# Routing of tokens to experts done in small pieces beside each causal attention group

**Trace summary.** One profiled execution on the slowest core, in us unless ns is written; L12 is line 12 of the kernel. 1 busy time (PEld: TensorE's weight loads), 2 busy tenths in 40 slices (PEclk: granted clock), 3 DMA queues, 4 the chain that ended last, 5 costly groups with the idle time before them and its releaser, 6 DMA issues.

```text
span 1128.1 us, 21988 instructions
## 1 busy us (share of the span) xinstructions
PE 934.3 (83%) x7210; PEld 713.2 (63%) x7210; DVE 665.4 (59%) x3058; ACT 673.0 (60%) x1339; POOL 464.4 (41%) x508
## 2 busy tenths in 40 slices
PE   1234888879888979999999999946999999999996
PEld 1222555556555556666666666535888888889896
DVE  1344889879887766676766656374433434433332
ACT  2013888877888877887787778435443443443431
POOL 6666465444000110223222212213476676676654
PEclk7565999999999969999999998655999999999999
DMA  7233232232011100011011012143473455474352
GB/s 196 42 59 54 58 66 38 50 60 37 19 29 24 35 2 1 2 34 34 2 34 34 4 32 62 34 82 34 88 110 68 89 110 75 78 114 74 53 56 28
DMA packets 64259, 59.23 MB, mean 53 GB/s; under 512 B 17534, under 2 KB 55328, under 8 KB 64160
## 3 DMA queue, kind: packets, MB, share of 16 engines
q0 software_dynamic: 26112, 27.89, 18.0%
q1 hardware_dynamic: 38048, 30.12, 10.3%
HBM read 35.28 MB, written 16.39 MB: 46 GB/s over the span
## 4 chain that ended last, share of the span: by engine, by line
PE 55%; DVE 14%; ACT 11%; issue 7%; POOL 6%; DMA 4%; SPq 2%; ACTq 0%; POOLq 0%; DVEq 0%
PE ps_scores L724 13%; PE ps_ring L716 9%; PE ps_ring L965 7%; PE ps_ring L724 6%; POOL got L547 4%; PE ps_scores L965 4%; PE ps_scores L839 4%; ACT square L1061 3%; PE ps_ctx L856 3%; PE ps_scores L842 3%; SPq L458 2%; DVE probs L1329 2%; DMA got<-place_rows,id_now 2%; PE ps_ring L796 1%; ACT prob_t L1054 1%
## 5 line engine op out<-in xcount | busy, mean ns | idle before, releaser
L598 POOL DMA_INDIRECT out<-z_t,slots_now x80 | 135.3, 1692 | 102.1 <-DVE z_t L1624 83.0
L1168 ACT ACTIVATE probs<-ps_scores,fc_bias 128x512 f32<-128x512 f32 (+1 forms) x144 | 88.3, 617 | 146.9 <-PE ps_scores L724 143.7
L1054 ACT ACTIVATE prob_t<-ps_ring 128x512 f32<-128x512 f32 x192 | 113.8, 595 | 34.9 <-PE ps_ring L716 32.9
L716 PE MATMUL ps_ring<-ident,probs 128*128 128x128 f32 x768 | 127.8, 292 | 5.6 <-DVE x_hi L1222 2.5
L1061 ACT ACTIVATE square<-ps_scores 128x1024 f32<-128x1024 f32 x96 | 98.3, 1024 | 45.5 <-PE ps_scores L839 44.3
L1329 DVE CUSTOM_DVE_ANT_0 probs<-ps_scores,causal 128x128 f32<-128x128 f32 x384 | 88.8, 286 | 58.4 <-PE ps_scores L842 58.0
L1077 ACT ACTIVATE probs<-probs,neg_max 128x128 f32<-128x128 f32 x384 | 120.7, 395 | 3.6 <-DVE neg_max L1329 3.6
L965 PE MATMUL ps_ring<-work,probs 128*128 128x192 f32 x672 | 115.9, 328 | 5.6 <-ACT probs L1168 5.4
L1323 DVE CUSTOM_DVE_ANT_0 probs<-square 128x128 f32<-128x128 f32 x384 | 89.0, 286 | 46.2 <-ACT square L1061 43.1
L965 PEld LDWEIGHTS ps_ring<-work,probs 128*128 128x128 f32 x672 | 109.2, 190 | 9.4 <-issue 9.4
L724 PE MATMUL ps_scores<-x_hi,fc_hi 128*128 128x512 f32 (+1 forms) x288 | 105.1, 370 | 7.4 <-DVE x_hi L1608 4.8
(11 more groups left out here) (211 smaller groups left out, 2207.3 us busy)
## 6 DMA issues: line engine op xcount, KB each, us to landing
k<-k_signed SPq DMA_DIRECT2D x192, 32.0 KB
work<-pj_w SPq DMA_DIRECT2D x8, 576.0 KB, 4.4
token_in<-xin SPq DMA_DIRECT2D x8, 384.0 KB, 3.5
out<-resid SPq DMA_DIRECT2D x8, 384.0 KB, 4.3
vals<-fc_w SPq DMA_DIRECT2D x8, 384.0 KB, 3.4
vals<-fc_w SPq DMA_DIRECT2D x16, 192.0 KB, 4.2
out<-z_t,slots_now POOLq DMA_INDIRECT x80, 3.6
token_in<-xin SPq DMA_DIRECT2D x8, 128.0 KB, 4.3
```

The costliest lines, as they stand in the source:

```text
L598: gp.indirect_dma_start(out[:, :], bass.IndirectOffsetOnAxis(slots_now[:, u, 1, t:t + 1], 0), slot_y[:, o, :], None, compute_op=ALU.add).t ...
L716: return pe.transpose(dst, src, ident[0:n, 0:n])
L1054: sc.activation(prob_t[:, s % 2, :, :], src.rearrange("p (h q) -> p h q", h=4), ACT.Exp if p is mag else ACT.Copy).then_inc(ring_free[i], 1)
L1168: sc.activation(hidden[:, c % 2, f_, 0:128 * nt], ps_scores[:, i, 0:128 * nt], ACT.Gelu, bias=fc_bias[:, e, f_:f_ + 1]).then_inc(gelu_done ...
```

**Old kernel.**

| | us |
|---|---|
| median of 3 runs | 1126.58 (1125.38 to 1136.05) |
| the profiled execution's own time | 1129.93 |
| its span | 1128.1 |
| PE / ACT / DVE / POOL busy in the span | 934.3 / 673.0 / 665.4 / 464.4 |
| mean granted TensorE clock | 0.908 of full speed |
| routing in the chain | 745.5 to 775.8 |

**Task.**

```python
cap = int(math.floor(K * TRAIN_CAPACITY * N / E))       # 1280 slots for each expert
logits = (x @ w_g).reshape(N, E)
_, topk_idx = jax.lax.top_k(logits, K)                  # K = 2
hot = jax.nn.one_hot(topk_idx, E, dtype=jnp.int32)
sel = hot.sum(axis=1) > 0
router_probs = jax.nn.softmax(jnp.where(sel, logits, NEG_INF), axis=-1)
exp_mask = hot.transpose(1, 0, 2)
exp_rank = jnp.cumsum(exp_mask.reshape(K * N, E), axis=0) - 1
exp_rank = exp_rank.reshape(K, N, E)
exp_mask = exp_mask * (exp_rank < cap).astype(jnp.int32)
exp_rank = jnp.sum(exp_mask * exp_rank, axis=-1)
exp_weights = exp_mask.astype(x.dtype) * router_probs[None]
...
h = jax.nn.gelu(jnp.einsum('ecd,edf->ecf', xb, fc_w) + fc_b, approximate=False)
out = jnp.einsum('ecf,efd->ecd', h, pj_w) + pj_b
y = jnp.einsum('nec,ecd->nd', cb_weight, out)
```

**Modification.** Routing is cut by causal group (the last one by pairs of sequences) and each step of it is a piece of one slot of the pass that follows. Ranks and the map of slots become two more fills of the ring. The counts of earlier groups are carried in an extra row of `hots`, and the map is summed in SBUF (`slot_map`) group by group, with the token's number in two bfloat16 parts. Second choices are placed from an expert's last slot downwards, so that no total of the first choices is needed for them; those that fall on slots used by first choices are dropped at the end (`used`). Weights are stored with each group. The first expert's weights are rounded in four quarters, over four slots. The last group's steps stand one slot later than before.

```diff
-SPLIT_SLOT = 4
+SPLIT_SLOT = 3
...
-LAST_LAGS = {"ctx": 4, "ctxT": 5, "out": 7, "scale": 7, "norm": 9, "zT": 10, "keep": 11, "logits": 12}
+LAST_LAGS = {"ctx": 5, "ctxT": 6, "out": 8, "scale": 8, "norm": 10, "zT": 11, "keep": 11, "logits": 13}
...
+LAST = 2 * GROUPS - 1
+BATCHES = lambda number: ((0, 2), (2, 4)) if number == LAST else ((0, 4),)
+ROUTE = {"rank": 1, "slots": 2, "low": 3, "high": 4, "parts": 5, "weights": 6, "map": 7}
+LAST_ROUTE = ({"rank": 2, "slots": 4, "low": 4, "high": 5, "parts": 5, "weights": 5},
+              {"rank": 1, "slots": 1, "low": 1, "high": 1, "parts": 1, "weights": 2, "map": 2})
+def route_due(number, at):
+    some = []
+    for b, (first, end) in enumerate(BATCHES(number)):
+        lags = LAST_ROUTE[b] if number == LAST else ROUTE
+        some += [(what, b) for what, lag in lags.items() if at == lags_of(number)["logits"] + 3 * (end - 1) + lag]
+    return some
...
+    fills += [f for f in route_due(number, at - STEPS) if f[0] in ("rank", "map")]
...
+            def store_weights(g):
+                sp.wait_ge(weights_made, g + 1)
+                rows_ = token_in[bass.ds(GROUP * 128 * g, GROUP * 128), 256:ROW].rearrange("(t p) k -> p t k", p=128)
+                with nc.allow_non_contiguous_dma(reason="two weights a row"):
+                    sp.dma_start(rows_, weight[:, bass.ds(GROUP * g, GROUP), :]).then_inc(weights_stored, 16)
...
                 store_rows(g)
+                store_weights(g)
...
+                elif kind == "rank":
+                    first, end = BATCHES(number)[s]
+                    width = TOPK * EXPERTS
+                    pe.wait_ge(hot_ready, batch_no(number, s))
+                    tiles = lambda a, b: dst[:, width * (a - first):width * (b - first)]
+                    pe.matmul(tiles(first, end), below[:, :], hots[:, 1 + first:1 + end, :], start=True, stop=False,
+                              skip_group_check=True)
+                    for t in range(-1, end - 1):
+                        to = max(t + 1, first)
+                        last = pe.matmul(tiles(to, end), ones_b[:, :],
+                                         hots[:, 1 + t:2 + t, :].to_broadcast([128, end - to, width]),
+                                         start=False, stop=(t == end - 2), skip_group_check=True)
+                    if number == LAST and end == GROUP:
+                        for t in range(1 + GROUP):
+                            last = pe.matmul(dst[:, 256:256 + width], ones_b[:, :], hots[:, t, :],
+                                             start=(t == 0), stop=(t == GROUP), skip_group_check=True)
+                elif kind == "map":
+                    pe.wait_ge(lows_made, batch_no(number, s))
+                    pe.wait_ge(parts_made, batch_no(number, s))
+                    for k in range(TOPK):
+                        for t in range(GROUP):
+                            last = pe.matmul(dst[:, 2 * HIGH * k:2 * HIGH * (k + 1)], low_hot[:, TOPK * t + k, :],
+                                             high_part[:, TOPK * t + k, :, :], start=(t == 0), stop=(t == GROUP - 1),
+                                             skip_group_check=True)
...
-            pe.wait_ge(hot_ready, 1)
-            hots = hot[:, :, :].rearrange("p t e -> p (t e)")
-            pe.matmul(ps_scores[:, 0, :], below[:, :], hots, start=True, stop=True)
-            pe.matmul(ps_scores[:, 1, :], ones_b[:, :], hots, start=True, stop=True).then_inc(ranked, 1)
-            chunks = TOPK * SEQS // PAIRS_AT_ONCE
-            for q in range(chunks):
-                pe.wait_ge(hots_made, q + 1)
-                k, at = divmod(q, chunks // TOPK)
-                for j in range(PAIRS_AT_ONCE):
-                    last = pe.matmul(ps_scores[:, 2 + k, 0:HIGH], low_hot[:, q % HOT_RING, j, :],
-                                     high_hot[:, q % HOT_RING, j, :], start=(at == 0 and j == 0),
-                                     stop=(at == chunks // TOPK - 1 and j == PAIRS_AT_ONCE - 1))
-                last.then_inc(hots_used, 1)
...
+                if kind == "rank":
+                    now, pairs, tt = tiles_of(number, s)
+                    act.wait_ge(gap_ready, batch_no(number, s))
+                    sc.activation(gap[:, 1, tt], gap[:, 0, tt], ACT.Exp).then_inc(gap_exp, 1)
...
+            def first_weights_high(quarter):
+                act.wait_ge(raw_loaded, 48)
+                c, some = quarter // 2, slice(FF // 2 * (quarter % 2), FF // 2 * (quarter % 2) + FF // 2)
+                sc.activation(fc_hi[:, 0, c, some], raw_fc[:, c, some], ACT.Copy).then_inc(first_high, 1)
...
-                    if (p, slot) == (2 * GROUPS, SPLIT_SLOT):
-                        expert_weights_high(0, 0)
+                    if p == 2 * GROUPS and 0 <= slot - SPLIT_SLOT < 4:
+                        first_weights_high(slot - SPLIT_SLOT)
...
-            act.wait_ge(gap_ready, 1)
-            sc.activation(gap[:, 1, :], gap[:, 0, :], ACT.Exp).then_inc(gap_exp, 1)
-            for q in range(TOPK * SEQS // PAIRS_AT_ONCE):
-                act.wait_ge(ones_made, q + 1)
-                for j in range(PAIRS_AT_ONCE):
-                    c = PAIRS_AT_ONCE * q + j
-                    last = sc.activation(high_hot[:, q % HOT_RING, j, :], high_one[:, q % HOT_RING, j, :], ACT.Copy,
-                                         scale=token_no[:, c:c + 1])
-                last.then_inc(hots_made, 1)
...
+                elif kind == "rank":
+                    dve.wait_ge(ring_full[i], n + 1)
+                    take_ranks(number, s, free, n, src)
+                elif kind == "map":
+                    dve.wait_ge(ring_full[i], n + 1)
+                    if number > GROUPS:
+                        dve.wait_ge(map_added, number - GROUPS)
+                    ve.tensor_tensor(slot_map, src[:, 0:TOPK * 2 * HIGH].rearrange("p (k a n) -> p k a n", k=TOPK, a=2),
+                                     slot_map, ALU.add).then_inc(map_added, 1)
+                    dve.wait_ge(map_added, number - GROUPS + 1)
+                    dve.sem_inc(free, 1)
...
+                    for b, (first, end) in enumerate(BATCHES(number)):
+                        if s == end - 1:
+                            mark_choices(number, b)
...
+            def split_first_weights(quarter):
+                dve.wait_ge(first_high, quarter + 1)
+                c, some = quarter // 2, slice(FF // 2 * (quarter % 2), FF // 2 * (quarter % 2) + FF // 2)
+                last = ve.tensor_tensor(fc_lo[:, 0, c, some], raw_fc[:, c, some], f(fc_hi[:, 0, c, some]), ALU.subtract)
+                if quarter == 3:
+                    last.then_inc(raw_split, 1)
...
+            def mark_choices(no, b):
+                done = batch_no(no, b)
+                now, pairs, tt = tiles_of(no, b)
+                dve.wait_ge(cau.named("ordered"), tt.stop)
+                ve.tensor_tensor(gap[:, 0, tt], best[:, tt, 1], best[:, tt, 0], ALU.subtract).then_inc(gap_ready, 1)
+                ve.tensor_copy(chosen[:, now, :], best_at[:, tt, 0:TOPK]).then_inc(chosen_made, 1)
+                dve.wait_ge(number_made, 1)
+                dve.wait_ge(chosen_made, done)
+                pick = chosen[:, :, :].rearrange("p t k -> p (t k)")[:, pairs]
+                n_pairs = pairs.stop - pairs.start
+                ve.tensor_tensor(hots[:, 1 + now.start:1 + now.stop, :].rearrange("p t (k e) -> p (t k) e", e=EXPERTS),
+                                 number[:, 0:EXPERTS].unsqueeze(1).to_broadcast([128, n_pairs, EXPERTS]),
+                                 pick.unsqueeze(2).to_broadcast([128, n_pairs, EXPERTS]),
+                                 ALU.is_equal).then_inc(hot_ready, 1)
+            def take_ranks(no, b, free, n, src):
+                done = batch_no(no, b)
+                now, pairs, tt = tiles_of(no, b)
+                nt, width = now.stop - now.start, TOPK * EXPERTS
+                dve.wait_ge(hot_ready, done)
+                if no == LAST and now.stop == GROUP:
+                    ve.tensor_tensor(used[:, :].rearrange("p (e n) -> p e n", e=EXPERTS),
+                                     in_expert.unsqueeze(1).to_broadcast([128, EXPERTS, CAP_TILES]),
+                                     src[:, 256:256 + EXPERTS].unsqueeze(2).to_broadcast([128, EXPERTS, CAP_TILES]),
+                                     ALU.is_ge)
+                ve.tensor_tensor(rank_hot[:, pairs, :].rearrange("p (t k) e -> p t (k e)", k=TOPK),
+                                 src[:, 0:nt * width].rearrange("p (t w) -> p t w", w=width),
+                                 hots[:, 1 + now.start:1 + now.stop, :], ALU.mult).then_inc(free, 1)
+                if no < LAST:
+                    with nc.allow_low_precision(reason="counts below 33"):
+                        ve.tensor_reduce(hot_sum[:, :], hots[:, :, :].rearrange("p t w -> p w t"), AX.X, ALU.add
+                                         ).then_inc(sums_made, 1)
+                dve.wait_ge(free, n + 2)
```

(164 more changed lines are left out.)

52 lines of the change are left out of this document (14 added, 38 removed).

**Estimate beforehand.** The prediction took routing in the tail as all on the chain and TensorE as nearly full in the causal stage (37.2 of 40 us). Sum: 1126.6 - 20 + 14 = 1120.6, say 1121 us; range 1107 to 1136.

**Effect.** New time over old: 1.0099, so slower.

The changed kernel took 1138.68 us (median of 4 runs, 1137.33 to 1139.05), the kernel before 1125.98 (4 runs, 1123.26 to 1136.05): ratio 1.0099, 95% interval 1.0061 to 1.0138. It is slower by 1%, and the time lies above the range that was given. The profiled executions have spans of 1136.5 and 1128.1 us. The one of the kernel before took 1129.93 us, 3.95 above its median, so the spans differ by 8.4 us where the medians differ by 12.7.

What follows compares the result with a forecast made beforehand.

Steps and rivals of the forecast that it cites:

- The gain: Tail, routing start to first gather: 31.4 us shrinks to 12 to 13, about 18.5 saved; with rounding 20 us.
- the rounding of weights in quarters: In the drain: rounding in quarters stops holding VectorE and ScalarE up, about 1.5 us more saved.
- the store of the last weights: Tail: weights are written behind the map and their store must land before the gather, 3.5 us more.
- VectorE's added work: Causal stage, slots 8 to 15: about 7.3 us more per group on VectorE, which works 28.8 of 40.
- the small steps: VectorE, per group: the rest of 7.3 us after comparisons of 1.1 and 0.7 and parts of 1.3.
- What is absorbed: Causal stage: VectorE's added work is partly absorbed, the rest stalls TensorE: 1 us in each of seven passes.
- The strongest way to the other side: Causal stage: hardly anything absorbed, each pass grows 4 us; 28 - 20, 1135 us; slower by over 1%: 0.14.
- TensorE's added products: Causal stage: thirteen added short products per group, about 1 us, count fully since TensorE works 37.2 of 40 us.
- the experts: Expert stage after the routing: keeps its length.
- the account: Causal stage, narrowed pieces: VectorE's work in nearly full slots stalls TensorE; narrowing gives stage about 260, time about 1123 us.

**Why the prediction was wrong.**

The main cause of the measured outcome: the routing's pieces were put on VectorE in slots of each causal pass in which it had almost no time left, so they held back the scores of the following slots, and the causal stage (from the first store of finished rows to the last) grew by 24.7 us (251.5 to 276.2). That is more than the 19.8 us by which the tail behind it shrank. It is shown by moving the same pieces of six of the eight groups to slots in which VectorE had been waiting. With them moved, and their products with them, the kernel took 1123.4 us in place of 1138.7, and the stage 258.7 in place of 276.2 in the profiled executions, at the same busy time of VectorE (202.5 and 202.2 us). With the products left out in both, so that only VectorE's pieces moved, it took 1118.0 in place of 1137.9.

- **The gain, forecast at 18.5 us in the tail and 1.5 from the rounding of weights in quarters: nearly right, 4 us short.** The block from the routing's start to the first gather, forecast to shrink from 31.4 to 12 or 13 us, went to 10.4 us. From the last store of rows to the gather it went from 33.9 to 14.0, that is 19.8 less, since the pieces of the last group's first pair of sequences now stand ahead of the last choices. As forecast, the store of the last weights (2.16 us and 0.78 us of issue) ends last. With the seven other groups' routing left out, so that only the gain was left, the kernel took 1111.9 us against 1127.9, 16.0 less where 20 had been forecast.
- **VectorE's added work, forecast at 7.3 us per group: too much.** Between the kernel with and without the seven groups' pieces it is 38.8 us, 5.5 per group. The 128x1024 comparison took 1.22 us (forecast 1.1) and the 128x640 one 0.82 (0.7), the parts 0.38 and 0.53 together (1.3). The rest, the small steps, comes to 2.6 us a group where 4.2 had been left for them, and that is most of the difference. The parts read bfloat16, the comparisons f32. The Trainium skill, VectorE: DVE Perf Modes, section "The perf-mode tier table", lets `tensor_scalar` on bfloat16 in SBUF run up to four times as fast; the trace agrees in direction, 0.38 us for 640 elements where the comparison that reads f32 took 0.82, though no run changed the type alone.
- **What is absorbed, forecast at all but 1 us per group: this is the step that failed.** With the seven groups' routing left out the stage took 249.5 us. So of the 38.8 us added to VectorE 26.7 came back as time of the stage (276.2 less 249.5), 3.8 a group where 2 had been forecast with TensorE's part. The kernel's time says the same: 26.8 us (1138.7 less 1111.9) where 14 had been forecast. The rows were read rightly where they showed waits of 0.86 and 1.44 us in front of two slots (11 and 14), but those were most of the idle time in front of the slots 9 to 14, into which most of the 5.5 us went. VectorE's other waits for scores, such as 1.61 and 1.75 us in front of slots 5 and 8, lie outside the stretch where the pieces stood, and idle time in another slot takes nothing up: in this kernel TensorE writes new scores only when VectorE has read those that stood in their place. TensorE waited for that 8 times in the stage of the changed kernel, 4.5 us together, and not once in the kernel before nor in the one with the pieces moved. The strongest way to the other side had described just this, at 1135 us, and was held for too unlikely.
- **TensorE's added products, forecast at 1 us per group "fully": wrong in the changed kernel.** With the products and their turns of the ring left out it took 1137.9 us against 1138.7. With VectorE's pieces in the other slots they cost about 0.6 us a pass (39.8 against 39.2 us for one full pass), 0.8 by the kernels' times (1123.4 against 1118.0 us), near the forecast.
- **Not forecast: TensorE's clock.** It fell to half for a few microseconds in three of the four full passes (from one store of rows to the next) of the changed kernel (mean clocks of 0.92, 0.92 and 0.96) and in one of the kernel before (0.96). A pass with such a fall took 40.0 us where its neighbour without one took 38.8, and 44.0 against 42.3 in the changed kernel, so that two more falls are worth about 3 of the 24.7 us. That is an estimate from passes, not from a run that changed the clock alone, and what brings a fall about is not shown. The Trainium skill, TensorE: Matmul & The Clock Gate, section "Part 1: The HAM clock gate", says that half rate is the default state and activity releases it. The trace agrees on the two levels, 1.00 and 0.50. It does not single out the activity: one fall came behind 4 us in which TensorE was busy for 3.27, and none behind 4 us with 2.87.
- **Forecast as equal: the experts.** They took 353.0 us in place of 351.1. The first gather took 5.66 us to land, 3.64 before; it now starts right behind the loads of expert weights, issued at 780.97 and 781.45. That these loads slow it was not tried.
- **Left open:** the rounding in quarters was not tried by itself. In the kernel with the last group's routing alone, which has it and the later slots of the last group, the last two intervals between stores of rows were 59.4 us together against 60.0 before, so all of this gave little. Narrowing the comparisons and parts took 16.1 us from VectorE and gave back only 8.4 us of the stage, half of what the account forecast; why the share is so low was not followed up slot by slot.

**What to carry to other kernels.**

The share of busy time of an engine over a stage (here 64% in the kernel before) does not tell whether it can take more work: in this pipeline of slots, where TensorE and VectorE hand one tile of scores back and forth, each slot has its own limit, and idle time in another slot does not help. So list the wait in front of each slot before placing work, and put a piece only where the wait there is longer than the piece: the same routing of seven groups cost 26.8 us of the kernel's time in one row of slots and 11.5 with six of the groups in another (1138.7 and 1123.4 us, less the 1111.9 without it). Even that was too little to win: the tail had given 16.0, and 1123.4 us is not clearly below the kernel before. A block that is taken off the end is paid for at the rate of the slots to which it goes.

**What the runs showed of the hardware that was not expected.**

TensorE's granted clock fell to half although TensorE was busy for more than 80% of the time in the 4 us ahead (3.27 of 4.00) and waited 0.73 us at most. In the fourth pass of the same execution it waited 0.91 and 1.05 us, was busy for 2.87 of 4 us, and the clock stayed at 1.00. So neither figure alone tells whether a fall follows.

How often it fell differs between the kernels, each seen in one execution. In the changed kernel it fell in three of four full passes (0.92, 0.92 and 0.96), without the products in all four (0.92, 0.89, 0.88 and 0.92), and in one of four before and in both kernels with the pieces moved. Whether leaving the products out lowers the clock is not shown: the execution that was profiled took 1142.5 us, 4.5 above the median of its kernel.
